# The third quarter's bias ahead of the quantised tile, five buffers for x, one more slot for kernel rows, loads first in SyncE's loop

## The edit

In ScalarE's loop the third quarter's bias stands before `quant` of the next chunk instead of behind it. x has five buffers instead of four. A new tile `k_in` serves kernel rows; the rows' slots are dealt out anew, so that xc1 and t1 carry one row each and x1 none, and the waits for those tiles follow. The constants `c_big` come in one load into x4, ahead of the first DMA transpose. In SyncE's loop the load of x stands before the transpose and the store.

```diff
--- before.py
+++ after.py
@@ -25,6 +25,8 @@
 
 NB = 2
 
+NX = 5
+
 TURNS = ["k0", "k1", "k2", "i0", "k3", "k4", "z0", "k5", "k6", "k7", "k8", "k9", "k10", "k11", "k12", "k13", "k14", "k15"]
 BY_POOL = (5, 6, 7, 8, 10, 11, 14)
 BACK_ACT = ["k0.0", "k1.0", "k1.1", "k3.0", "k4.0", "i0.1", "k3.1", "z0.0", "z0.1", "k5.0", "k6.0", "k6.1", "k7.0", "k7.1",
@@ -46,7 +48,7 @@
 def build_nc(n_seq, seq_len):
     NCH = n_seq * seq_len // CH
     LAST = NCH - 1
-    nc = bass.Bass("TRN2", target_bir_lowering=False)
+    nc = bass.Bass("TRN2", target_bir_lowering=False, dynamic_dma_scratch_size=1024)
 
     def din(name, shape, dt=F32):
         return nc.dram_tensor(name, shape, dt, kind="ExternalInput").ap()
@@ -70,8 +72,9 @@
 
     with es:
         kq = sb("kq", [128, ND * D], BF16)
-        x_t = [sb(f"x{i}", [128, D], F32) for i in range(4)]
+        x_t = [sb(f"x{i}", [128, D], F32) for i in range(NX)]
         xc_t = [sb(f"xc{i}", [128, D], F32) for i in range(2)]
+        k_in = sb("k_in", [128, D], F32)
         t1 = sb("t1", [128, D], F32)
         g_t = sb("g", [128, D], F32)
         sc_bc = sb("sc_bc", [128, D], F32)
@@ -133,7 +136,7 @@
         st_t = [sb(f"st{i}", [128, 32], F32) for i in range(3)]
         ln_t = [sb(f"ln{i}", [128, 16], F32) for i in range(3)]
         kq3 = kq[:].rearrange("p (j f) -> p j f", f=D)
-        wo_st, be_st, wu_st, sk_st = x_t[3][:, 0:512], x_t[3][:, 512:1024], x_t[3][:, 1024:1536], q8[:].bitcast(F32)
+        wo_st, be_st, sk_st, wu_st = (x_t[4][:, 512 * b:512 * (b + 1)] for b in range(4))
 
         px = ps("px", [128, D], F32)
         py = [ps(f"py{i}", [128, 512], F32) for i in range(2)]
@@ -141,15 +144,15 @@
         pt = ps("pt", [128, 512], F32)
 
         kstage = [px[:].bitcast(F16)[:, 1024 * b:1024 * (b + 1)] for b in range(4)]
-        slots = [x_t[2], x_t[3], g_t, t1, xc_t[1], x_t[1], spare, x_t[2], x_t[3], g_t, t1, xc_t[1], spare, x_t[2], x_t[3], g_t]
+        slots = [x_t[2], x_t[3], g_t, t1, xc_t[1], x_t[4], spare, k_in, x_t[2], x_t[3], g_t, k_in, spare, x_t[2], x_t[3], g_t]
         kslot = [v[:] if v is not spare else v[:].bitcast(F32) for v in slots]
 
 
         d_const = semaphore("d_const")
         d_big = semaphore("d_big")
         d_k = [semaphore(f"d_k{i}") for i in range(ND)]
-        d_x = [semaphore(f"d_x{i}") for i in range(4)]
-        d_out = [semaphore(f"d_out{i}") for i in range(4)]
+        d_x = [semaphore(f"d_x{i}") for i in range(NX)]
+        d_out = [semaphore(f"d_out{i}") for i in range(NX)]
         d_z = [semaphore(f"d_z{i}") for i in range(2)]
         d_i = [semaphore(f"d_i{i}") for i in range(2)]
 
@@ -215,7 +218,7 @@
             return st_t[c % 3], ln_t[c % 3]
 
         def landed(c):
-            return 16 * (c // 4 + 1)
+            return 16 * (c // NX + 1)
 
         def turned(c):
             return 16 * ((c + 1) // 2)
@@ -257,13 +260,13 @@
 
                 def load_x(c):
                     s, t0 = place(c)
-                    if c >= 4:
-                        sp.wait_ge(d_out[c % 4], landed(c - 4))
-                    elif c == 3:
+                    if c >= NX:
+                        sp.wait_ge(d_out[c % NX], landed(c - NX))
+                    elif c == 4:
                         sp.wait_ge(pool_wout, 2)
-                    elif c >= 1:
-                        sp.wait_ge(*quantised((0, 5, 13)[c]))
-                    sp.dma_start(out=x_t[c % 4][:], in_=dx[s, t0:t0 + CH, :]).then_inc(d_x[c % 4], 16)
+                    elif c >= 2:
+                        sp.wait_ge(*quantised(c + 11))
+                    sp.dma_start(out=x_t[c % NX][:], in_=dx[s, t0:t0 + CH, :]).then_inc(d_x[c % NX], 16)
 
                 def turn_z(c):
                     if c >= 2:
@@ -280,7 +283,7 @@
                 def store(c):
                     s, t0 = place(c)
                     sp.wait_ge(pool_add, 4 * c + 4)
-                    sp.dma_start(out=dout[s, t0:t0 + CH, :], in_=x_t[c % 4][:]).then_inc(d_out[c % 4], 16)
+                    sp.dma_start(out=dout[s, t0:t0 + CH, :], in_=x_t[c % NX][:]).then_inc(d_out[c % NX], 16)
 
                 sp.dma_start(out=cst[:], in_=dcst).then_inc(d_const, 16)
                 load_k(0)
@@ -290,29 +293,28 @@
                 load_x(1)
                 for n in range(9, 16):
                     load_k(n)
+                sp.wait_ge(*quantised(5))
+                sp.dma_start(out=x_t[4][:], in_=dbig).then_inc(d_big, 16)
                 turn_z(1)
                 load_x(2)
-                sp.wait_ge(*quantised(14))
-                for o, a, b in ((x_t[3][:, 0:1024], 0, 1024), (sk_st, 1024, 1536), (wu_st, 1536, 2048)):
-                    sp.dma_start(out=o, in_=dbig[:, a:b]).then_inc(d_big, 16)
                 turn_ix(1)
                 load_x(3)
                 turn_z(2)
                 for i in range(1, NCH):
+                    if i + 3 < NCH:
+                        load_x(i + 3)
                     if i + 1 < NCH:
                         turn_ix(i + 1)
                     store(i - 1)
-                    if i + 3 < NCH:
-                        load_x(i + 3)
                     if i + 2 < NCH:
                         turn_z(i + 2)
                 s, t0 = place(LAST)
                 for q in range(4):
                     sp.wait_ge(dve_add, q + 1)
-                    sp.dma_start(out=dout[s, t0:t0 + CH, quarter(q)], in_=x_t[LAST % 4][:, quarter(q)]).then_inc(
-                        d_out[LAST % 4], 16)
-                for a in range(4):
-                    sp.wait_ge(d_out[a], 16 * (NCH // 4) + (48 if a == LAST % 4 else 0))
+                    sp.dma_start(out=dout[s, t0:t0 + CH, quarter(q)], in_=x_t[LAST % NX][:, quarter(q)]).then_inc(
+                        d_out[LAST % NX], 16)
+                for a in range(NX):
+                    sp.wait_ge(d_out[a], 16 * len(range(a, NCH, NX)) + (48 if a == LAST % NX else 0))
 
             @block.tensor
             def _(pe):
@@ -565,9 +567,9 @@
 
                 def stats(c, part):
                     for q in (2 * part, 2 * part + 1):
-                        b = v.bn_stats(t24[:, 6 * q:6 * q + 6], x_t[c % 4][:, quarter(q)])
+                        b = v.bn_stats(t24[:, 6 * q:6 * q + 6], x_t[c % NX][:, quarter(q)])
                         if q == 0:
-                            b._wait_ge(d_x[c % 4], landed(c))
+                            b._wait_ge(d_x[c % NX], landed(c))
                     return b
 
                 def mean(c, behind_evac=None):
@@ -605,7 +607,7 @@
                     if c == 0:
                         v.wait_ge(act_sc, q + 1)
                         if q == 0:
-                            v.wait_ge(*quantised(10))
+                            v.wait_ge(*quantised(3))
                     v.tensor_tensor_reduce(t1[:, quarter(q)], py[q % 2][:], sc_bc[:, quarter(q)], 1.0,
                                            0.0 if q == 0 else st[:, 7 + q:8 + q], OP.mult, OP.max,
                                            st[:, 8 + q:9 + q])._wait_ge(pe_y, 4 * c + q + 1).then_inc(dve_evac, 1)
@@ -777,7 +779,7 @@
                 for q in range(4):
                     f = quarter(q)
                     step.up(v.tensor_tensor(g_t[:, f], px[:, f], g_t[:, f], OP.mult)._wait_ge(act_g, LAST + q + 1))
-                    v.tensor_tensor(x_t[LAST % 4][:, f], x_t[LAST % 4][:, f], g_t[:, f], OP.add)._wait_ge(
+                    v.tensor_tensor(x_t[LAST % NX][:, f], x_t[LAST % NX][:, f], g_t[:, f], OP.add)._wait_ge(
                         dve_step, step.n).then_inc(dve_add, 1)
 
             @block.scalar
@@ -802,16 +804,16 @@
 
                 def center(c):
                     st, _ = cell(c)
-                    s.wait_ge(d_x[c % 4], landed(c))
+                    s.wait_ge(d_x[c % NX], landed(c))
                     if c == 1:
-                        s.wait_ge(*quantised(11))
+                        s.wait_ge(*quantised(4))
                     elif c == 2:
                         s.wait_ge(dve_skip, NB)
                     elif c == 3:
                         s.wait_ge(pool_z, 2)
                     if c >= 2:
                         s.wait_ge(act_seed, 4 * (c - 2) + 4)
-                    s.activation(xc_t[c % 2][:], x_t[c % 4][:], AF.Identity, bias=st[:, 2:3], scale=1.0)._wait_ge(
+                    s.activation(xc_t[c % 2][:], x_t[c % NX][:], AF.Identity, bias=st[:, 2:3], scale=1.0)._wait_ge(
                         dve_nmean, c + 1).then_inc(act_xc, 1)
 
                 def quant(c):
@@ -949,9 +951,9 @@
                 bias(2, 1)
                 for i in range(2, NCH):
                     gate(i - 1)
+                    bias(i, 2)
                     if i + 1 < NCH:
                         quant(i + 1)
-                    bias(i, 2)
                     seed(i)
                     bias(i, 3)
                     square(i)
@@ -1028,7 +1030,7 @@
                         pool_rstd, 1)
 
                 def add(c, q):
```

(4 more changed lines are left out.)

## What the kernel has to compute

```python
x = L0_attn_x                                   # (16, 2048, 2048) float32
xn = _layernorm(x)
s = _L0_attn_ref(xn, ...)                       # second norm, rank-8 recurrence, skip term, rank-32 feed-forward
g = silu(_L0_ffn_ref(xn, kernel, bias))         # the 2048 x 2048 product:
    xq = fake_quant(x, 8, -1); kq = fake_quant(kernel, 8, 0)
    y  = relu(xq @ kq + fake_quant(bias, 8, -1))
    return fake_quant(y, 8, -1)                 # a maximum over each whole row
x = x + s * g
```

## The kernel as it stood

| what | value |
|---|---|
| time, median of 3 runs | 603.95 us (602.93 to 604.16) |
| the profiled execution's own time | 602.78 us |
| its span, slowest core | 601.2 us (all cores 597.2 to 601.2) |
| busy PE, PEld | 557.2 us (93%), 277.3 us (46%) |
| busy DVE, ACT, POOL | 511.6 (85%), 517.5 (86%), 452.9 us (75%) |
| chain that ended last, PE's share | 84% of the span |
| granted TensorE clock, mean of each core | 0.982 to 0.988 |

### Its profile

One profiled execution on the slowest core, in us unless ns is written; L12 is line 12 of the kernel. 1 busy time (PEld: TensorE's weight loads), 2 busy tenths in 40 slices (PEclk: granted clock), 3 DMA queues, 4 the chain that ended last, 5 costly groups with the idle time before them and its releaser, 6 DMA issues.

```text
span 601.2 us, 10433 instructions; the slowest of 8 cores (597.2 to 601.2 us)
## 1 busy us (share of the span) xinstructions
PE 557.2 (93%) x3568; PEld 277.3 (46%) x3568; DVE 511.6 (85%) x1170; ACT 517.5 (86%) x499; POOL 452.9 (75%) x689
## 2 busy tenths in 40 slices
PE   4369689999999999999999999999999999999992
PEld 4356454444444444444444444444444444444441
DVE  3977988888888889888899888888889888899855
ACT  3587889899998888999898899999999999998964
POOL 5746877877777788778888877777788778878840
PEclk9988799999999999999999999999999999999997
DMA  7949865767776767667767766776766677766513
GB/s 242 337 172 305 275 176 141 209 195 196 207 210 191 203 202 188 185 194 205 202 184 177 207 196 196 208 210 202 194 201 190 166 209 207 203 183 176 139 73 140
DMA packets 141541, 118.65 MB, mean 197 GB/s; under 512 B 130352, under 2 KB 130352, under 8 KB 131376
## 3 DMA queue, kind: packets, MB, share of 16 engines
q1 hardware_dynamic: 141488, 117.99, 68.5%
HBM read 51.91 MB, written 33.55 MB: 142 GB/s over the span
## 4 chain that ended last, share of the span: by engine, by line
PE 84%; POOL 4%; DMA 4%; DVE 3%; ACT 3%; issue 1%; SPq 0%; POOLq 0%; ACTq 0%; DVEq 0%
PE py L388 71%; PE pu L405 3%; DMA xc<-L_ffn_kernelT 3%; PE px L424 2%; PE px L453 2%; PE px L327 1%; PE py L461 1%; PE pt L446 1%; PE px L439 1%; DMA cst<-c_small 1%; POOL x L1031 1%; DVE kst L557 1%; ACT junk L790 1%; POOL k L985 1%; PE pu L436 1%
## 5 line engine op out<-in xcount | busy, mean ns | idle before, releaser
L388 PE MATMUL py<-kq,ixT 128*128 128x512 bf16 x2048 | 466.2, 380 | 1.1 <-ACT kq L800 1.1
L388 PEld LDWEIGHTS py<-kq,ixT 128*128 128x128 bf16 x2048 | 193.7, 98 | 228.1 <-ACT py L844 11.5
L1031 POOL TENSOR_TENSOR x<-x,g 128x512 f32<-128x512 f32 x124 | 155.1, 1273 | 57.1 <-DVE g L660 54.7
L869 ACT ACTIVATE junk<-px 128x2048 bf16<-128x2048 f32 x32 | 60.0, 1876 | 46.5 <-PE px L439 46.5
L844 ACT ACTIVATE py<-brow,st 128x512 f32<-128x512 f32 x128 | 86.6, 677 | 3.0 <-DVE st L609 2.9
L660 DVE TENSOR_TENSOR g<-px,g 128x512 f32<-128x512 f32 x124 | 77.0, 683 | 6.6 <-ACT g L880 6.6
L568 DVE BATCH_NORM_STATS2 t<-x 128x6 f32<-128x512 f32 x128 | 81.6, 680 | 0.0
L609 DVE CUSTOM_DVE_ANT_0 t<-py,sc_bc,st 128x512 f32<-128x512 f32 x96 | 71.6, 746 | 11.6 <-PE py L388 8.8
L586 DVE TENSOR_REDUCE st<-xc 128x1 f32<-128x2048 f32 x32 | 72.8, 2275 | 0.0
L1012 POOL TENSOR_SCALAR zix<-xc,ln 128x2048 bf16<-128x2048 f32 x32 | 65.4, 2045 | 4.6 <-ACT xc L814 1.2
L814 ACT ACTIVATE xc<-x,st 128x2048 f32<-128x2048 f32 x32 | 63.7, 1992 | 1.2 <-POOL k L985 0.6
(11 more groups left out here) (167 smaller groups left out, 604.7 us busy)
## 6 DMA issues: line engine op xcount, KB each, us to landing
x<-L_attn_x SPq DMA_DIRECT2D x32, 1024.0 KB, 5.2
out<-x SPq DMA_DIRECT2D x31, 1024.0 KB, 3.9
x<-L_ffn_kernelT SPq DMA_DIRECT2D x7, 1024.0 KB, 14.7
g<-L_ffn_kernelT SPq DMA_DIRECT2D x3, 1024.0 KB, 12.6
t<-L_ffn_kernelT SPq DMA_DIRECT2D x2, 1024.0 KB, 16.1
xc<-L_ffn_kernelT SPq DMA_DIRECT2D x2, 1024.0 KB, 18.9
spare<-L_ffn_kernelT SPq DMA_DIRECT2D x2, 1024.0 KB, 21.1
out<-x SPq DMA_DIRECT2D x4, 256.0 KB, 2.4
```

Source lines behind the costliest of these rows:

```text
L388: y = pe.matmul(bank[:], ixT[c % 2][:, 128 * j:128 * (j + 1)], kq[:, D * j + 512 * q:D * j + 512 * (q + 1)], start=False, stop=(j == ND - ...
L1031: g.tensor_tensor(x_t[c % 4][:, quarter(q)], x_t[c % 4][:, quarter(q)], g_t[:, quarter(q)], OP.add)._wait_ge(dve_gated, 4 * c + q + 1).the ...
```

## Timing with the edit

The edit cost 1.4% of the run time.

The changed kernel takes 612.46 us at the median, the kernel before 604.06 us in the same runs. The ratio is 1.0139, 95% interval 1.0119 to 1.0159: about 8.4 us slower. Executions in which one die's granted clock fell are left out of every ratio; here that is one of four, 696 us with clocks of 0.82 to 0.84 on one die. The profiled execution took 611.9 us, its slowest core 610.4 us.

What follows compares the result with a forecast made beforehand. From about 105 us TensorE's work and small stalls were taken to bound each chunk at some 16.1 us; before that, the kernel rows' path. 603.95 - 2.4 + 2.9 gave near 604.5 us, range 598.7 to 608.5.

Steps and rivals of the forecast that it cites:

- two terms of 2.9 and 2.4 us: Steady chunks: 0.1 us net lost each, over 29 chunks 2.9 us; kernel rows before the steady stream: 2.4 us gained.
- 0.1 us a chunk comes back at the bias: Third quarter's weight load no longer waits 0.41 us for the bias; 24 products take 5.34 instead of 5.44 us.
- GpSimd's last reserve: GpSimd's norm steps in each steady chunk: a 0.36 us wait for ScalarE's square, of which 0.1 is needed anyway.
- almost no slack at the hidden rows: TensorE in each steady chunk: hidden rows reach it 0.3 us later, with almost no slack there to absorb that.
- GpSimd's slide: The quantised tile ends 0.6 us later, so GpSimd's integer numbers, three adds and norm steps start 0.6 us later.
- the half: A TensorE stall lets GpSimd catch up, so half the 0.4 us gap, 0.2 us a chunk, is counted.
- a gap of 0.4 us: TensorE's stall in each steady chunk: hidden rows 0.3 us later against a TensorE running 0.1 us ahead.
- the first part: Kernel rows through ScalarE, GpSimd and loads, before about 105 us: three waits freed, 2.4 us credited.
- The forecast steps: First part: GpSimd quantises row 10 some 1.5 us sooner, row 11 some 2; ScalarE centres near 62.9 instead of 65.31 us.

## Looking back

### Where the prediction was right and where it was wrong

**The main cause.** The kernel became slower because the third quarter's bias, put ahead of the quantised tile on ScalarE, makes that tile later, and with it GpSimd's integer numbers, its three adds and the second norm, which stand in one queue. The hidden rows come late to TensorE in each chunk, and the distance from chunk to chunk goes from 16.11 to 16.37 us. This swap alone, in the kernel before, gave 611.08 us against 603.03 us, ratio 1.0127. The changed kernel with this swap undone gave 604.84 us against the same 603.03. With the swap alone and half of GpSimd's last add left out, TensorE no longer waited, the distance was 16.01 us and the time 600.85 us against 603.59.

**The direction.** It was hardly forecast. The sum, near 604.5 us, lay 0.55 us above the kernel before, the difference of two terms of 2.9 and 2.4 us, with a chance of 0.46 for slower and 0.34 for faster. The measured 612.46 us lies above the upper end of the range, 608.5 us.

**Right: what binds.** The prediction said that 0.1 us a chunk comes back at the bias (measured: 24 products in 5.34 us instead of 5.44), that GpSimd's last reserve was the wait for ScalarE's square, and that TensorE had almost no slack at the hidden rows. All three hold, but two sizes behind the second were too large. GpSimd's slide was put at 0.6 us; counted from `turn_hidden` (303.42 us after) to the start of the numbers (311.75 us) it went from 7.87 to 8.33 us, so 0.46 us. These lines of the kernel before show why; its numbers start at 307.95 us:

```profile
300.08 0.33 PE L446 MATMUL pt<-cst,hfS 128*128 128x128 f32 x1
...
305.62 2.08 ACT L821 ACTIVATE zix<-xc,c,st 128x2048 f16<-128x2048 f32 x1
...
306.59 1.27 POOL L1031 TENSOR_TENSOR x<-x,g 128x512 f32<-128x512 f32 x1 [1.58 <-DVE g L660]
```

The tile itself starts 0.62 us later against `turn_hidden` (5.54 us before; 309.58 less 303.42, 6.16 us, after), but before, GpSimd's first add ended 0.16 us after the tile, so the tile had that much to spare. Of the reserve, put at 0.36 less 0.1 us, 0.19 us was used (0.36 less the 0.17 that remains), and 0.46 less 0.19 is 0.27 us, the growth of the distance.

**Wrong: the half.** The prediction put the hidden rows 0.3 us late against a TensorE that runs 0.1 us ahead, a gap of 0.4 us. The step that failed is "a stall gives GpSimd time to catch up, so I take half": half the gap less the 0.1 us left 0.1 us net a chunk, 2.9 us in all. Without the half the same terms give 0.3 us a chunk, and 0.27 us was measured. GpSimd doesn't catch up, because in the trace its chain starts behind the stall: hidden rows, their transpose, the first quarter of the next product, VectorE's reading of that quarter, the bias, the tile, the numbers, the adds, the norm and the hidden rows again. It is a ring of 16.38 us that is run through once a chunk, and the chain of waits shows no slack in it. A stall of TensorE thus delays GpSimd's next round by as much, and the ring sets the distance: the whole 0.27 us stays in every chunk. TensorE, with the 0.1 us gained at the bias, only waits longer at the hidden rows. From `turn_hidden` of the second chunk on that is 28 times 0.26 and once 0.35 us, 7.7 us in all, where 2.9 was forecast.

**Missed: the loads first.** The prediction gave no price to the load of x ahead of the transpose in SyncE's loop, and no reason for that. In the changed kernel this load is issued at 309.89 us, before the transpose of the integer numbers at 313.74 us; before, it came 8 us after it. For the tile ixT the trace says, min/median/max (the issue in ns), first of the kernel before and then of the changed one, both on core 2:

```profile
L278 SPq DMA_TRANSPOSE ixT<-zix x31: 1317/1846/2992, 82.0 to 567.6; - x31
...
DMA to landing us min/median/max: 4.2/4.3/6.1
```

```profile
L281 SPq DMA_TRANSPOSE ixT<-zix x31: 1770/3017/4108, 80.4 to 576.1; - x31
...
DMA to landing us min/median/max: 4.3/4.9/7.5
```

The issue takes 3.0 us instead of 1.8 at the median, and the slowest landing 7.5 us instead of 6.1. Two to four chunks of each core came late, and on seven of the eight cores TensorE waits for the transposed tile in one or two of them. With the load put back behind the store the issue took 1.8 us again on that core, no chunk was late, and the ratio fell from 1.0139 to 1.0103, some 2.2 us.

**A little too much: the first part.** Credited were 2.4 us for waits that the new slots of kernel rows and the earlier loads free ahead of the steady run of chunks. In the two profiled executions the first `turn_hidden` of the latest core came 0.8 us earlier (93.4 to 92.5 us), on the mean of the cores 0.6 us. One such pair says little: the core shown after was 0.6 us behind already at GpSimd's first operation on the constants (17.17 against 16.59 us). Over the profiled executions of all eight kernels, that of the latest core came at 93.4 to 94.2 us in the four with the old slots and at 91.7 to 92.5 us in the four with the new ones, 1.9 us earlier on the mean. So this term was nearly right. The forecast steps were smaller, on the cores shown: ScalarE centred 1.2 us sooner and not 2.4, GpSimd quantised row 11 0.9 us sooner and not 2; with the 0.6 us of the start allowed for, that is 1.8 and 1.5 us. ScalarE's later wait for TensorE's transposes, 2.33 instead of 2.00 us there, lies anywhere from nothing to that on the other cores of the two kernels, so what held back the rest stays open.

Together: 604.06 less 0.8, plus 7.7, plus 1.8 for the late chunks of the slowest core, is 612.8 us; with 1.9 us for the first part it is 611.7 us. Measured were 612.46 us, and the last microsecond isn't settled.

### What to carry to other kernels

Where several engines are over 75% busy, follow the delayed item through every engine until it comes back to its own start. If the ring closes within one round, what exceeds the reserves in it stays, round after round. Moving one instruction ahead of another then gains the wait that it ends (here 0.1 us) only as long as the reserve in the other one's queue covers the delay; here 0.46 us of delay met 0.19 us of reserve, and the loss was 0.27 us a chunk. Wait and reserve both stand in the profile before. Before a step is moved back in a queue, count what waits for its end, through stores, buffers and loads too.

### What the runs showed of the hardware

In the changed kernel with GpSimd's norm steps moved ahead of its last add (630.75 us), that add of 128x512 float32 started 0.07 us ahead of VectorE's 128x128 float32 scaling of the hidden rows. The scaling took 1.29 us and ended 0.09 us after the add; beside GpSimd's 128x1 steps it takes 0.29 us. The median of 32 went from 286 to 1,285 ns. The Trainium skill's page "SBUF — State Buffer" says in "SBUF: two separate sides" that VectorE and GpSimd share one pair of ports as an exclusive lock, where whoever starts first holds it for its whole instruction and the other waits (for VectorE only in some of its instructions). This trace agrees, if the scaling is one of those instructions, which no run here shows otherwise: it ended only behind the add.

A load of 1 MB from the same queue ahead of a DMA transpose raised the transpose's issue from 1.8 to 3.0 us at the median and its longest landing from 6.1 to 7.5 us; with that load alone put back behind the transpose and the store they were 1.8 and 5.9 us (all on core 2).
